# Cross-attention and a recurrent block: three parts of denominators inverted during attention, and the first two feed-forward pairs woven into the last exponent scores

**Profile.** How to read it: one execution, slowest core, us unless ns; L and a number is a source line. 1 busy time by engine, 2 the same in 40 slices (tenths; PEclk the granted TensorE clock), 3 DMA queues, 4 the chain that set the end, 5 groups by cost and what they waited for, 6 DMA issues and landing times. The chain is left out here.

```text
span 736.7 us, 11418 instructions
## 1 busy us (share of the span) xinstructions
PE 569.5 (77%) x3728; PEld 299.5 (41%) x3728; DVE 509.4 (69%) x1038; ACT 338.6 (46%) x647; POOL 321.1 (44%) x367
## 2 busy tenths in 40 slices
PE   1379988999898858698687977887888788875544
PEld 1223333333333212343354554655565555553323
DVE  3367897889898840665424999797979788875721
ACT  3114887888788865222322344344434333323222
POOL 3654466456544001232134666465656555553110
PEclk9955999999999985588858899999999989987686
DMA  7556657676776444354116154224150505151000
GB/s 227 144 133 134 162 141 218 169 161 176 200 173 152 118 107 135 118 143 135 51 30 158 40 120 105 68 60 113 43 131 16 131 14 129 32 128 29 0 15 14
DMA packets 84441, 80.53 MB, mean 109 GB/s; under 512 B 10240, under 2 KB 74016, under 8 KB 84384
## 3 DMA queue, kind: packets, MB, share of 16 engines
q1 hardware_dynamic: 79904, 73.53, 38.7%
q10 hardware_dynamic: 4480, 6.29, 3.2%
HBM read 48.08 MB, written 31.46 MB: 108 GB/s over the span
## 5 line engine op out<-in xcount | busy, mean ns | idle before, releaser
L271 DVE TENSOR_REDUCE mx<-bank 128x2 f32<-128x512 f32 x256 | 168.0, 684 | 36.5 <-PE bank L153 31.4
L219 ACT ACTIVATE prob<-bank 128x512 f32<-128x512 f32 x256 | 147.1, 603 | 52.5 <-PE bank L160 49.4
L153 PE MATMUL bank<-KS,QS 48*128 48x256 bf16 x512 | 100.6, 291 | 22.2 <-ACT prob L219 9.2
L160 PE MATMUL bank<-QS,KS 50*128 50x256 bf16 x512 | 99.4, 289 | 10.0 <-DMA QS<-mT 9.0
L175 PE MATMUL bank<-prob,VA 128*32 128x256 f32 x1024 | 88.0, 418 | 0.2 <-ACT prob L219 0.2
L828 POOL TENSOR_TENSOR g_xm<-g_z,g_xa 128x256 f32<-128x256 f32 x80 | 61.0, 787 | 39.9 <-DVE g_z L1191 39.9
L1202 DVE TENSOR_TENSOR_SCAN g_S<-bank,g_a 128x256 f32<-128x256 f32 x128 | 76.9, 660 | 0.0
L844 POOL TENSOR_TENSOR g_a<-g_vbc,g_k 128x1016 f32<-128x1016 f32 x32 | 75.8, 2368 | 0.0
L153 PEld LDWEIGHTS bank<-KS,QS 48*128 48x128 bf16 x512 | 29.5, 96 | 103.3 <-DVE mx L271 63.5
L314 POOL TENSOR_TENSOR parts<-rest,zero 128x512 bf16<-128x512 f32 x16 | 16.6, 1038 | 99.3 <-DVE rest L289 99.3
L1191 DVE SCALAR_TENSOR_TENSOR g_z<-bank,g_vec,g_sx 128x256 f32<-128x256 f32 x80 | 34.3, 476 | 24.5 <-PE bank L907 21.6
(11 more groups left out here) (144 smaller groups left out, 1100.7 us busy)
## 6 DMA issues: line engine op xcount, KB each, us to landing
g_vbc<-v_scratch SPq DMA_DIRECT2D x32, 512.0 KB, 7.2
raw_scratch<-raw SPq DMA_DIRECT2D x16, 512.0 KB, 3.4
stack_scratch<-parts SPq DMA_DIRECT2D x32, 192.0 KB, 2.9
QS<-stack_scratch SPq DMA_DIRECT2D x32, 192.0 KB, 3.4
KS<-stack_scratch SPq DMA_DIRECT2D x32, 192.0 KB, 4.5
xin<-in_x_ctx ACTq DMA_DIRECT2D x16, 256.0 KB, 3.1
stack_scratch<-parts SPq DMA_DIRECT2D x32, 128.0 KB, 2.8
q_scratch<-qkvT SPq DMA_DIRECT2D x16, 128.0 KB, 3.6
```

What stands on the lines that cost most here:

```text
L153: m = nc.tensor.matmul(SM[s % 2][:, a * T:(a + 1) * T], QS[b.slot][rows, 2 * tp + a, qb * 128:(qb + 1) * 128], KS[b.slot][rows, 2 * tp + a ...
L160: m = nc.tensor.matmul(SC[u % 2][:, a * T:(a + 1) * T], KS[cur.slot][rows, 2 * tp + a, kb * 128:(kb + 1) * 128], QS[cur.slot][rows, 2 * tp ...
L219: nc.scalar.activation(prob[u % NPROB][:, :, :].rearrange("p a t -> p (a t)"), SC[u % 2][:, :], ACT.Exp, scale=1.0 / math.sqrt(D0)).then_i ...
L271: nc.vector.tensor_reduce(mx[:, qb, NTILE * hh + 2 * tp:NTILE * hh + 2 * tp + 2], SM[hh][:, :].rearrange("p (a t) -> p a t", a=2), AX_X, A ...
```

**Old kernel.**

- time, median of 3 runs (lowest, highest): 737.98 us (734.18, 742.49)
- the profiled execution's own time, its span: 738.52 us, 736.7 us
- PE, DVE, ACT, POOL busy: 77%, 69%, 46%, 44% of the span
- ACT exponential `prob<-bank` (L219), x256: 147.1 us, 603 ns each
- DVE maxima `mx<-bank` (L271), x256: 168.0 us, 684 ns each
- POOL `f_cn<-f_ctx,f_rden` (L522), x8: 10.2 us, idle before 73.4 us, released by DMA `f_q<-q_scratch`

**Computes.**

```python
B, C, T, H = 16, 128, 256, 16                       # DH = 8, all float32
q  = layer_norm(transpose(x   + pos_enc), ln_q)     # (B, T, C)
kv = layer_norm(transpose(ctx + pos_enc), ln_kv)
Q, K, V = split(q @ Wq), split(kv @ Wk), split(kv @ Wv)
attn = einsum('bhqd,bhkd->bhqk', Q, K) / sqrt(DH)
ctx  = einsum('bhqk,bhkd->bhqd', softmax(attn), V)
r = merge(ctx) @ Wo + q
h = layer_norm(r, ffn_ln)
x = transpose(gelu(h @ W1 + b1) @ W2 + b2 + r)      # W1: 128x256, W2: 256x128
return recurrent_block(x, ctx, ...)                 # a scan over 128 positions, 32 heads, and its own feed-forward part
```

**Change tried.** The denominators are cut into three chunks (batches 0 to 7, 8 to 11, 12 to 15), each in a tile of 128 x 256 instead of 512 columns, moved by four transfers instead of two. The first is read after turn 10, inverted within turn 11 and stored after it; the second is read after turn 15 and inverted at the start of turn 16; the third follows in the feed-forward stage. The loads of pairs 0 and 1 are issued after turn 14. Five pieces of pairs 0 and 1 on TensorE and one on ScalarE become "guests" of turns 16 and 17 of attention, ahead of the unit that their key names; the feed-forward loop leaves these out. The loop on TensorE and the other engines is unrolled, the feed-forward stage uses other PSUM banks (one for the transposed residual instead of two), and the recurrence's first group another one.

```diff
 attention
-    def tensor(pe):
+    def tensor(pe, guests):
         def run(p):
             for s in range(UNITS):
...
+                if (p["v"], s) in guests:
+                    guests[p["v"], s]()
...
 (the same in scalar(act, guests) and vector(dve, guests))

 feed_forward
-DEN_CHUNKS = ((0, 12), (12, 16))
+DEN_CHUNKS = ((0, 8), (8, 12), (12, 16))
+NDEN = len(DEN_CHUNKS)
+EARLY = 2
...
-    Y, T1, T2, FF, O = pb[0], (pb[1], pb[6]), pb[2], pb[3:5], pb[5]
+    Y, T1, T2, FF, O = pb[0], pb[1], pb[6], (pb[7], pb[2]), pb[3]
...
     def load_denominators(sp, k):
-        for g2 in range(2):
-            src = scr["raw"][b0:b1].rearrange("b (j r) g q -> (b j) r g q", j=4)[:, D0, 2 * g2:2 * g2 + 2, :]
-            sp.dma_start(den[k][n * g2:n * g2 + n, :].rearrange("p (g q) -> p g q", g=2), src).then_inc(den_in, 16)
+        src = scr["raw"][b0:b1].rearrange("b (j r) g q -> (b j) r g q", j=4)[:, D0, :, :]
+        for g in range(4):
+            sp.dma_start(den[k][n * g:n * g + n, :], src[:, g, :]).then_inc(den_in, 16)
     def store_reciprocals(sp, k):
+        sp.wait_ge(den_done, k + 1)
...
+        view = scr["rden"][b0:b1].rearrange("b j d g q -> (b j) d g q")
+        for g in range(4):
+            sp.dma_start(view[:, :, g, :], den[k][n * g:n * g + n, :].unsqueeze(1).broadcast_to((n, D0, T))).then_inc(den_out, 16)
...
     def load(sp, n):
...
+        sp.wait_ge(den_out, (chunk_of(n) + 1) * DEN)
         sp.dma_start(rden[a.slot][:, :, :], src_r).then_inc(f_in[a.slot], 16)
         sp.dma_start(q_t[a.slot][:, :, :], src_q).then_inc(f_in[a.slot], 16)
...
     def sync(sp):
-        load_denominators(sp, 1)
-        with sp.Fori(1, NPAIR // 2 - 1) as it:
-            for c in (0, 1):
-                load(sp, Pair(it, c))
-        store_reciprocals(sp, 1)
-        sp.wait_ge(den_out, 64)
-        for c in (NPAIR - 2, NPAIR - 1):
-            load(sp, Pair(0, c))
+        load(sp, 3)
+        load_denominators(sp, NDEN - 1)
+        load(sp, 4)
+        store_reciprocals(sp, NDEN - 1)
+        for n in range(5, NPAIR):
+            load(sp, n)
...
+    def tensor(pe):
+        def projected(n):
+            pe.wait_ge(f_ctx, n + 1)
+            need(pe, f_r, n)
+            nc.tensor.matmul(Y[:, :], wo[:, :], cn[n % 2][:, :], start=True, stop=True).then_inc(f_y, 1)
+        def channels(n):
+            pe.wait_ge(f_normed, n + 1)
+            need(pe, f_h, n)
...
+        def tokens(n):
+            need(pe, f_normed, n)
+            pe.wait_ge(f_r, n + 1)
...
+        def hidden(n):
+            pe.wait_ge(f_h, n + 1)
+            need(pe, f_ge, n)
...
         def run(nxt, a, b, c):
+            if a and a.n >= EARLY:
+                projected(a.n)
+            if b and b.n >= EARLY - 1:
+                channels(b.n)
+            if a and a.n >= EARLY:
+                tokens(a.n)
             if c:
...
             if b:
+                hidden(b.n)
+        def opening():
+            pe.wait_ge(env["weights_in"], env["nweights"])
+            projected(0)
+        guests = {(NB, 4): opening, (NB, 7): lambda: tokens(0), (NB, 9): lambda: projected(1),
+                  (NB + 1, 3): lambda: channels(0), (NB + 1, 5): lambda: tokens(1)}
+        return guests, lambda then: iterations(pe, run, then)
...
+        def opening():
+            act.wait_ge(env["weights_in"], env["nweights"])
+            features(0)
+        return {(NB + 1, 5): opening}, lambda then: iterations(act, run, then)
...
-        iterations(dve, run, {1: [lambda: invert(dve, 1)], **then})
+        iterations(dve, run, {2: [lambda: invert(dve, NDEN - 1)], **then})

 program
-            def denominators():
-                phases[0]["stored"](sp, DEN_CHUNKS[0][1])
-                phases[1]["early_denominators"](sp)
-            phases[0]["sync"](sp, {NB - 1: denominators, NB: lambda: phases[1]["early_pairs"](sp)})
+            def chunk_in(k):
+                phases[0]["stored"](sp, DEN_CHUNKS[k][1])
+                ffn["load_denominators"](sp, k)
+            def opening_pairs():
+                ffn["load"](sp, 0)
+                ffn["load"](sp, 1)
+            def reciprocals_and_pair():
+                ffn["store_reciprocals"](sp, 1)
+                ffn["load"](sp, 2)
+            phases[0]["sync"](sp, {10: lambda: chunk_in(0), 11: lambda: ffn["store_reciprocals"](sp, 0),
+                                   14: opening_pairs, 15: lambda: chunk_in(1), 16: reciprocals_and_pair})
...
-            phases[0]["vector"](dve, {NB - 1: lambda: phases[1]["invert"](dve, 0)})
+            phases[0]["vector"](dve, {(11, 12): lambda: invert(dve, 0), (16, 0): lambda: invert(dve, 1)})
```

More of the change, by code:

```diff
@@ L112, in turn @@
             return Turn(v + off) if 0 <= v + off < NB else None
-        return {"x": turn(3), "a": turn(2), "l": turn(1), "b": turn(0), "h": turn(-1), "t": turn(-2)}
+        return {"v": v, "x": turn(3), "a": turn(2), "l": turn(1), "b": turn(0), "h": turn(-1), "t": turn(-2)}
     def stream(p, s):
@@ L206, in tensor, with scalar @@
         iterations(pe, run)
-    def scalar(act):
+    def scalar(act, guests):
         def run(p):
@@ L259, in scalar, with vector @@
         iterations(act, run)
-    def vector(dve, then):
+    def vector(dve, guests):
         def run(p):
@@ L298, in run @@
                     nc.vector.tensor_tensor(mparts[:, :, :, 1, :], mh, mparts[:, :, :, 0, :], ALU.subtract).then_inc(mparts_ready, 1)
-        iterations(dve, run, then)
+        iterations(dve, run)
     def gpsimd(pool):
@@ L418, in feed_forward @@
     keep = env["keep"]
-    den = [keep(f"den{k}", [128, 512], F32) for k in range(len(DEN_CHUNKS))]
+    den = env["den"]
     ctx_t = [keep(f"f_ctx{s}", [128, FP, T], F32) for s in range(2)]
@@ L425, in feed_forward @@
     hT = [sb(f"f_h{s}", [128, FP * T], F32) for s in range(2)]
-    ge = [sb(f"f_ge{s}", [128, F0, FP * T], F32) for s in range(2)]
-    o = [sb(f"f_o{s}", [128, FP, T], F32) for s in range(2)]
     r = [sb(f"f_res{s}", [128, FP * T], F32) for s in range(2)]
@@ L431, in feed_forward @@
     first = sb("f_first", [128, 1], F32)
-    Y, T1, T2, FF, O = pb[0], (pb[1], pb[6]), pb[2], pb[3:5], pb[5]
+    ge = [sb(f"f_ge{s}", [128, F0, FP * T], F32) for s in range(2)]
+    o = [sb(f"f_o{s}", [128, FP, T], F32) for s in range(2)]
+    Y, T1, T2, FF, O = pb[0], pb[1], pb[6], (pb[7], pb[2]), pb[3]
     t2 = T2[:, :].rearrange("p (a t) -> p a t", a=4)
-    t1 = [bank[:, :].rearrange("p (a t) -> p a t", a=4) for bank in T1]
+    t1 = T1[:, :].rearrange("p (a t) -> p a t", a=4)
     den_in, den_done, den_out = sem("den_in"), sem("den_done"), sem("den_out")
@@ L443, in feed_forward, with plan @@
     IN = 6 * 16
-    def plan(it, c, static):
+    def plan(v):
         def pair(off):
-            return Pair(it, c + off) if not static or 0 <= c + off < NPAIR else None
+            return Pair(0, v + off) if 0 <= v + off < NPAIR else None
         return pair(1), pair(0), pair(-1), pair(-2)
     def iterations(engine, run, then):
[L452 to L456, removed]
-            for c in (0, 1):
-                run(*plan(it, c, False))
-        for v in range(NPAIR - 2, NPAIR + 2):
-            run(*plan(0, v, True))
+        for v in range(NPAIR + 2):
+            run(*plan(v))
             for step in then.get(v, ()):
@@ L467, in load_denominators, with chunk_of, load @@
         n = 4 * (b1 - b0)
-        for g2 in range(2):
-            src = scr["raw"][b0:b1].rearrange("b (j r) g q -> (b j) r g q", j=4)[:, D0, 2 * g2:2 * g2 + 2, :]
-            sp.dma_start(den[k][n * g2:n * g2 + n, :].rearrange("p (g q) -> p g q", g=2), src).then_inc(den_in, 16)
+        src = scr["raw"][b0:b1].rearrange("b (j r) g q -> (b j) r g q", j=4)[:, D0, :, :]
+        for g in range(4):
+            sp.dma_start(den[k][n * g:n * g + n, :], src[:, g, :]).then_inc(den_in, 16)
     def store_reciprocals(sp, k):
+        sp.wait_ge(den_done, k + 1)
         b0, b1 = DEN_CHUNKS[k]
         n = 4 * (b1 - b0)
[L476 to L481, removed]
+        view = scr["rden"][b0:b1].rearrange("b j d g q -> (b j) d g q")
+        for g in range(4):
+            sp.dma_start(view[:, :, g, :], den[k][n * g:n * g + n, :].unsqueeze(1).broadcast_to((n, D0, T))).then_inc(den_out, 16)
+    DEN = 4 * 16
+    def chunk_of(n):
+        return [k for k, (b0, b1) in enumerate(DEN_CHUNKS) if b0 <= n * FP < b1][0]
+    def load(sp, n):
+        a = Pair(0, n)
         raw = scr["raw"][bass.ds(a.n * 2, 2), :, :, :].rearrange("b (j r) g q -> j r g b q", j=4)
@@ L489, in load @@
             sp.dma_start(ctx_t[a.slot][32 * j:32 * j + 32, :, :], raw[j, 0:D0].rearrange("r g b q -> (r g) b q")).then_inc(f_in[a.slot], 16)
+        sp.wait_ge(den_out, (chunk_of(n) + 1) * DEN)
         sp.dma_start(rden[a.slot][:, :, :], src_r).then_inc(f_in[a.slot], 16)
         sp.dma_start(q_t[a.slot][:, :, :], src_q).then_inc(f_in[a.slot], 16)
[L493 to L500, removed]
-    def sync(sp):
-        load_denominators(sp, 1)
```

(87 more changed lines are left out.)

**Forecast.** It took waits at the hand-over from attention to feed-forward, neither an engine nor bandwidth, to set the pace; 9 + 15 + 2 - 4 = 22 us gained, all on the path, giving 716 us, range 705 to 728 us.

**After the run.** Run time went down by 1.4%.

The changed kernel takes 727.21 us (median of 4 runs, 725.13 to 738.68) against 737.55 us for the kernel before: a ratio of 0.9856, with a 95% interval of 0.981 to 0.9903. It is faster by about 10 us, and less than half of the 22 us that were forecast arrived. The profiled execution took 725.13 us. Three of the four runs lie between 725.13 and 727.36 us; the fourth, of 738.68 us, was a slow one.

A forecast was written before the change was run, and what follows sets the result against it.

The forecast's parts named there:

- the term of 9: Before the last sixteen score units: TensorE's 8.99 us idle goes, as the transfer of maxima no longer queues behind 1.5 MB; about 9 us.
- that of 15: Opening after attention: some 8 us in place of 22.9 us up to the hidden product of pair 1; 15 us gained.
- that of 2: Feed-forward stage: the late wait for the last denominators shrinks from 5.3 us to perhaps 3 us; 2 us gained.
- the cost of 4: During attention: two reciprocals on a busy VectorE, some 2 us, and larger bursts of transfers, some 2 us.
- its strongest rival: A guest's wait or pair's loads stop attention by 10 us, clock halves through tail and feed-forward: 741 us; no separate chance.
- a tail whose clock gain pays for the guests: Attention's tail: 15.3 us falls to some 11.5 us at full clock; guest products add about 4 us, taking that back.
- The 8.99 us stop: Kernel before, ahead of the last sixteen score units: TensorE idle for 8.99 us because the small transfer of maxima lands late.

**Why the prediction was right in direction and wrong in size.**

It forecast 716 us as a sum of 9 + 15 + 2 gained and 4 lost, 22 us; measured were 727.21 against 737.55 us, some 10 us. By the stretches of the profiled executions the term of 9 gave 3.4 us, that of 15 gave 15.8, that of 2 lost 1.0, and the cost of 4 was 7.8. The main cause of the gain is the hand-over: from the last row of maxima to the hidden product of the second pair the time fell from 55.0 to 35.9 us, and it was 30.2 to 43.4 us in all seven traced kernels with the new denominators and loads. Without the "guests", the products woven into the last scores, it was 43.4 us, so by the traces they gave 7.5 us and the rest of the change 11.6 us; the tail ran at different clocks in the two, which blurs this split, and the whole time without them (728.76 us) shows no loss clear of the scatter. The main cause of the shortfall is that transfers put ahead of the small row of maxima, and one inversion put ahead of a guest's operand, made or lengthened stops of TensorE during attention, most of them with a stretch at half clock behind: the five turns before the last maxima took 73.6 us in place of 65.8 us, and the tail behind them 29.5 us, where it took 23.7 us without the guest's wait. The prediction named this way, a guest's wait or a pair's loads ahead of a row of maxima, as its strongest rival, at 741 us; but it gave it no term in its sum.

- *"Some 8 us in place of 22.9 us: 15 us", the opening behind attention.* Right: from the last store of sums to the second pair's hidden product 22.1 us became 6.3 us, 15.8 us. With no guests it was 15.9 us.
- *"Two reciprocals on a busy VectorE, some 2 us, and larger bursts of transfers during attention, some 2 us."* This cost was mis-sized, 7.8 us in place of 4, and a part of it had another reason: order. With the read, the store and the first two pairs' loads issued behind the row of maxima (the inversion moved along with them, and no work was left out), the five turns took 69.9 us, and in a second kernel 68.4 us, against 73.1 to 75.0 us in five kernels that issue them ahead; so order was worth some 4 to 5 us. The stop in turn 12 at the first unit that needs the new row, of 0.84 to 3.85 us in those five, was gone. With the first reciprocal cut to 8 of 256 columns instead, turns 11 to 13 took 46.8 us in place of 47.9 us, which lies inside the 46.4 to 49.5 us of kernels that keep it whole; but where it met TensorE alone it stopped it by 1.0 to 1.2 us, and 2.6 to 4.1 us of the cost stayed with the better order. The prediction had the row of maxima queueing behind a store as the fault of the kernel before, and its sum did not ask whether the new places repeat it. The Trainium skill's "DMA: Bandwidth & Descriptors" (Queues, rings and completion order) says that each DMA engine takes a queue's descriptors in ring order; the traces show order at work, as the row issued behind the store, 9.8 us into turn 12, stopped TensorE until 13.9 us, and issued ahead of it, 6.9 us into the turn, did not; whether the ring held the row too, or only its late issue did, they do not tell. A stop in turn 11 stayed with the better order, 1.56 and 0.85 us; the kernel before has such stops in turns 5 and 10 (1.55 and 1.30 us), so it need not be the change's.
- *"The transfer of maxima no longer queues behind 1.5 MB: about 9 us", with a tail whose clock gain pays for the guests.* The 8.99 us stop went, but the tail (from the last maxima to the last store of sums) shrank by 3.4 us only, from 32.9 to 29.5 us. VectorE waited 4.83 us for the second part's denominators before it touched the residual that a guest needed; TensorE waited 2.81 us, and 6.3 us ran at a clock of 0.51. With that inversion put behind the residual, the tail took 23.7 us at full clock, 9.2 us less than before the change, and 24.0 us in a second kernel. So this is the step that failed by most, 5.6 us: the term took the full clock for granted, and did not see that one guest's operand hung on a DMA.
- *"The late wait shrinks from 5.3 us to perhaps 3 us", 2 us gained.* The wait for the last denominators vanished, since all steps from the second pair on but one took 5.1 to 5.8 us. But the loads of the fourth pair, issued behind the wait for all of attention's stores, stretched one step to 13.2 us, so that pairs 1 to 7 took 41.6 in place of 40.6 us. With these loads issued earlier, pairs 1 to 7 took 37.4 us, in a second kernel too. The prediction followed the last part's denominators and not the ordinary loads.

The three moves together (the transfers behind the row of maxima, the second inversion behind the residual, the fourth pair's loads earlier) brought back 14.5 us in the stretches of one profiled execution (708.05 us), and 7 us in the median (720.36 us), whose interval still touches that of the change. So these waits account for what the stretches lost; how much of it a typical execution gets back is not settled.

**What to carry to other kernels.**

When work is slipped into the spare time of an in-order queue, look at what the next small, urgent transfer behind it is and when its reader needs it: put the bulk behind it and not ahead. Before a product is placed as a guest in a busy stream, follow its operands back to the last DMA, and let no other wait on the producing engine come first. A stop of 2 us in the stream of TensorE can cost more than itself: price it with a half-clock stretch behind it, here some 4 to 28 us long where one came.

**What the runs showed of the hardware.**

Short stops were often followed by a longer loss of clock. In the changed kernel a stop of 1.81 us in a stream at 1.00 was followed by 0.50 from 210 to 216 us, and one of 2.81 us in the tail by 6.3 us at 0.51. With the transfers behind the row of maxima, one of 3.64 us was followed by 0.50 from 273 to 299 us, and the tail took 36.1 us, against 23.7 us for nearly the same work without a stop. But stops of 1.57 and 1.35 us in the changed kernel had no fall behind them, one of 3.85 us was followed by some 4 us at the lower level and one of 1.62 us by 28 us, so the length of the stop did not tell the length of the slow stretch. TensorE was busy nearly all the time in the slow stretches and the clock did not rise at once. The Trainium skill's "TensorE: Matmul & The Clock Gate" (Why this matters for your kernels) advises against idle gaps between bursts of matmuls, since the clock falls back; the traces agree on the fall, and show besides that a full stream need not bring the clock back soon: without guests the tail stayed at 0.50 from 269 to 297 us, with TensorE busy for 27.6 of 28 us.
